# Self-attention of a decoder layer: input rows one body ahead, layer norm, residual and weight loads in other places

### What does this kernel compute?

```python
def _layernorm(x, axis=-1, eps=1e-05):
    m = jnp.mean(x, axis=axis, keepdims=True)
    v = jnp.var(x, axis=axis, keepdims=True)
    return (x - m) / jnp.sqrt(v + eps)

def _L0_attn_ref(hidden_states, w_qkv, w_out):
    ...
    qkv = hidden_states @ w_qkv
    ...
    q = jnp.concatenate([_apply_rope(q[..., :ROT], sin, cos), q[..., ROT:]], axis=-1)
    k = jnp.concatenate([_apply_rope(k[..., :ROT], sin, cos), k[..., ROT:]], axis=-1)
    ...
    scores = jnp.einsum('bhqd,bhkd->bhqk', q, k) / jnp.sqrt(jnp.float32(HD))
    causal = jnp.tril(jnp.ones((S, S), dtype=bool))[None, None]
    scores = jnp.where(causal, scores, NEG_INF)
    probs = jax.nn.softmax(scores, axis=-1)
    attn = jnp.einsum('bhqk,bhkd->bhqd', probs, v)
    attn = attn.transpose(0, 2, 1, 3).reshape(B, S, H)
    return attn @ w_out

x = x + _L0_attn_ref(_layernorm(x, axis=-1), L0_attn_w_qkv, L0_attn_w_out)
x = x + _L0_xattn_ref(_layernorm(x, axis=-1), ctx_1024, L0_xattn_Wq, L0_xattn_Wk, L0_xattn_Wv)
x = x + _L0_ffn_ref(_layernorm(x, axis=-1), L0_ffn_w_gate, L0_ffn_w_up, L0_ffn_w_down)
```

### What does the change do?

- SyncE: the input rows `x_in` of a sequence are loaded one body earlier, into the buffer that the layer norm has just left. The query and key weights for the fold are loaded in body 14 and not at the start of body 15.
- GpSimd: the reciprocal standard deviation follows step 1 of the body, not step 2; the last weight magnitudes are added in body 14.
- ScalarE: at the start only the first weight block is copied before the turned layer norm; blocks 1 to 3 follow it. The magnitudes of the last piece move from body 15 to the end of body 14.
- VectorE: both halves of the statistics stand in step 0 (before: in steps 1 and 2), the layer norm at the end of step 2 (before: in step 3, behind the reciprocal of the sums), and the second half of the residual between the two low parts of step 1 (before: behind both). In body -1 the split of weight block 2 moves from step 1 to step 2.
- TensorE: in the first body a projection waits for the high part of its weights, and for the low part only ahead of the products that read it.

```diff
--- before.py
+++ after.py
@@ -166,12 +166,11 @@
             body(-1)
             body(0)
             body(1)
-            with engine.Fori(1, B // 2 - 1) as j:
+            with engine.Fori(1, B // 2 - 2) as j:
                 body(2 * j, parity=0)
                 body(2 * j + 1, parity=1)
-            body(B - 2)
-            body(B - 1)
-            body(B)
+            for b in range(B - 4, B + 1):
+                body(b)
 
         @block.sync
         def _(sp):
@@ -207,26 +206,21 @@
             def body(b, parity=None):
                 p = b % 2 if parity is None else parity
                 static = parity is None
-                here, ahead, ahead2, before, before2 = (not static or 0 <= b + n < B for n in (0, 1, 2, -1, -2))
-                if here and ahead2:
-
-                    sp.wait_ge(y_ready, 2 * b + 2)
-                    sp.dma_start(x_in[p][:], token_rows(x_rows, b + 2)).then_inc(x_loaded[p], 16)
+                here, ahead, ahead3, before, before2 = (not static or 0 <= b + n < B for n in (0, 1, 3, -1, -2))
+                if ahead3:
+
+                    sp.wait_ge(y_ready, 2 * b + 4)
+                    sp.dma_start(x_in[1 - p][:], token_rows(x_rows, b + 3)).then_inc(x_loaded[1 - p], 16)
                 if here:
 
                     if before2:
                         sp.wait_ge(x1_ready, 2 * b - 2)
                     sp.dma_start(x_res[p][:], token_rows(x_rows, b)).then_inc(res_loaded[p], 16)
-                if static and b == B - 1:
-
-                    for n, w in enumerate((w_q, w_k)):
-                        sp.wait_ge(w_abs_ready, B - 1 + n)
-                        sp.dma_start(w_raw[n][:], w.rearrange("(c p) n -> p c n", p=128)).then_inc(next_w_loaded, 16)
-                if static and b in (B - 2, B - 1):
-
-                    sp.wait_ge(y_ready, 2 * b + 2)
-                    sp.wait_ge(x1_stored[p], 16)
-                    sp.dma_start(x_in[p][:], token_rows(x1, p)).then_inc(x_loaded[p], 16)
+                if static and b in (B - 3, B - 2):
+
+                    sp.wait_ge(y_ready, 2 * b + 4)
+                    sp.wait_ge(x1_stored[1 - p], 16)
+                    sp.dma_start(x_in[1 - p][:], token_rows(x1, 1 - p)).then_inc(x_loaded[1 - p], 16)
                 if ahead:
                     stack(b + 1, 0)
                 if ahead:
@@ -241,6 +235,11 @@
 
                     sp.wait_ge(x1_ready, 2 * b)
                     sp.dma_start(token_rows(x1, b - 1), x1_out[1 - p][:]).then_inc(x1_stored[1 - p], 16)
+                if static and b == B - 2:
+
+                    for n, w in enumerate((w_q, w_k)):
+                        sp.wait_ge(w_abs_ready, B - 1 + n)
+                        sp.dma_start(w_raw[n][:], w.rearrange("(c p) n -> p c n", p=128)).then_inc(next_w_loaded, 16)
                 if ahead:
                     stack(b + 1, 1)
 
@@ -307,10 +306,12 @@
                         normalise(4 * b + g, g % 2)
                     if g % 2 == 0 and ahead:
                         rope(b + 1, g + 1)
-                    if g == 2 and ahead2:
+                    if g == 1 and ahead2:
                         reciprocal_std(b + 2, p)
-                if here:
+                if here and not (static and b == B - 1):
                     add_magnitudes(b, p)
+                if static and b == B - 2:
+                    add_magnitudes(B - 1, 1 - p)
 
             whole_run(pool, body)
 
@@ -321,7 +322,6 @@
                 nc.scalar.copy(w_hi[n][:], w_raw[n % 2][:]).then_inc(w_hi_ready, 1)
 
             weights_high(0)
-            weights_high(1)
 
             def turn_y(b):
 
@@ -386,6 +386,7 @@
                 if ahead:
                     turn_y(b + 1)
                 if static and b == -1:
+                    weights_high(1)
                     weights_high(2)
                     weights_high(3)
                 for s in range(NG):
@@ -415,9 +416,9 @@
                         attended(4 * b + s - 1, s, (s - 1) % NG)
                     if here and not last and s < 3:
                         magnitudes(b, p, s)
-                    if last and s == 0:
+                    if static and b == B - 2 and s == 3:
                         for m in range(3):
-                            magnitudes(b, p, m)
+                            magnitudes(B - 1, 1 - p, m)
 
             whole_run(act, body)
 
@@ -429,10 +430,10 @@
                 nc.vector.tensor_tensor(w_lo[n][:], w_raw[n % 2][:], w_hi[n][:].bitcast(F32),
                                         ALU.subtract).then_inc(w_lo_ready, 1)
 
-            def statistics(b, p, halves=(0, 1)):
+            def statistics(b, p):
 
                 dve.wait_ge(x_loaded[p], 16 * (b // 2 + 1) if isinstance(b, int) else 8 * b + (16 - 8 * p))
-                for t in halves:
+                for t in range(2):
                     nc.vector.bn_stats(bn[:, t, :], x_in[p][:, t, :]).then_inc(bn_step, 1)
 
             def aggregate(p):
@@ -542,29 +543,29 @@
                         turn_probs(4 * b + s - 1, (s + 1) % 2, 3)
                     if here:
                         reciprocal_sums(4 * b + s, s % 2)
-                    if s == 3 and ahead2:
-                        layernorm(b + 2, p)
                     if s % 2 and ahead:
                         qk_low(b + 1, s - 1)
+                    if s == 1 and before:
+                        residual(b - 1, 1 - p, 1)
+                    if s % 2 and ahead:
                         qk_low(b + 1, s)
-                    if static and b == -1 and s == 1:
-                        split_weights(2)
                     if s % 2 == 0 and ahead:
                         rope(b + 1, s + 1)
+                    if static and b == -1 and s == 2:
+                        split_weights(2)
+                    if s == 0 and ahead2:
+                        statistics(b + 2, p)
+                        dve.wait_ge(bn_step, 2 * b + 6)
+                    if s == 0 and ahead2 and not prev:
+                        aggregate(p)
                     if static and b == B - 1 and s >= 2:
                         folded_low(2 * s - 3)
-                    if s == 1 and before:
-                        residual(b - 1, 1 - p, 1)
-                    if s in (1, 2) and ahead2:
-                        statistics(b + 2, p, (s - 1,))
-                    if s == 2 and ahead2:
-                        dve.wait_ge(bn_step, 2 * b + 6)
-                    if s == 2 and ahead2 and not prev:
-                        aggregate(p)
                     if prev:
                         attended(4 * b + s - 1, s, (s - 1) % NG)
-                    if s == 2 and ahead2 and prev:
+                    if s == 0 and ahead2 and prev:
                         aggregate(p)
+                    if s == 2 and ahead2:
+                        layernorm(b + 2, p)
                     if static and b == -1 and s == 2:
                         split_weights(3)
 
@@ -574,12 +575,13 @@
         def _(pe):
             mm = nc.tensor.matmul
 
-            def product(out, left, right, chunks, low_ready=None):
+            def product(out, left, right, chunks, left_low=None, right_low=None):
 
 
                 for k, (i, j) in enumerate([(0, 0), (1, 0), (0, 1)]):
-                    if k == 2 and low_ready is not None:
-                        pe.wait_ge(*low_ready)
+                    for low in ((), (left_low,), (right_low,))[k]:
+                        if low is not None:
+                            pe.wait_ge(*low)
                     for c in chunks:
                         last = mm(out, left[i](c), right[j](c), start=(c == 0 and k == 0),
                                   stop=(c == KC - 1 and k == 2))
@@ -597,21 +599,23 @@
                 first = c == 0 and n == 0
                 if first:
                     pe.wait_ge(yt_hi_ready, 2 * b + 2)
+                weight_low = None
                 if isinstance(b, int) and b == 0 and c == 0:
-                    pe.wait_ge(w_lo_ready, n + 1)
+                    pe.wait_ge(w_hi_ready, n + 1)
+                    weight_low = (w_lo_ready, n + 1)
                 last = product(work[c % 2][:, n * S:(n + 1) * S],
                                [lambda k, w=w: w[n][:, k, c * 128:(c + 1) * 128] for w in (w_hi, w_lo)],
                                [lambda k, r=r: r[:, k, :] for r in (yt_hi, yt_lo)], range(KC),
-                               (yt_lo_ready, 2 * b + 2) if first else None)
+                               weight_low, (yt_lo_ready, 2 * b + 2) if first else None)
                 if n == 1:
                     last.then_inc(qk_psum, 1)
 
-            def project_tokens(left, block, t, half):
+            def project_tokens(left, block, t, half, weight_low=None):
 
                 return product(work[1 - t][0:T, :],
                                [lambda k, r=r: r[:, k, t * T:(t + 1) * T] for r in left],
                                [lambda k, w=w: w[block][:, k, :] for w in (w_hi, w_lo)],
```

(8 more changed lines are left out.)

### Where does the old version spend its time?

The page is one execution under the profiler, slowest core; times in us unless marked ns, Lnnn a source line. Parts: engine busy times, 40 slices in busy tenths (PEclk is TensorE's granted clock), DMA queues, the critical chain, the costliest instruction groups (busy, mean ns, idle before and its releaser), DMA issues. The chain is left out here.

```text
span 1543.9 us, 29929 instructions
## 1 busy us (share of the span) xinstructions
PE 1412.4 (91%) x10322; PEld 1123.6 (73%) x10322; DVE 1045.2 (68%) x1986; ACT 785.3 (51%) x2035; POOL 671.0 (43%) x735
## 2 busy tenths in 40 slices
PE   5899999999999998858999999999999699999998
PEld 4788888888788886547989989899888255555553
DVE  5777777777777776336665556656664688898895
ACT  3555656665565566324333443333432476676764
POOL 3666666666666665225544555445542111111110
PEclk9999999999999999978999999999999899999999
DMA  6666666666666666275566555665552621211211
GB/s 200 158 158 157 156 149 155 155 155 156 155 155 155 155 150 163 85 203 140 173 190 205 158 156 179 194 193 153 166 171 64 221 74 61 76 67 61 82 61 42
DMA packets 110032, 220.32 MB, mean 143 GB/s; under 512 B 12496, under 2 KB 43712, under 8 KB 109984
## 3 DMA queue, kind: packets, MB, share of 16 engines
q1 hardware_dynamic: 109984, 219.70, 50.8%
HBM read 132.61 MB, written 28.31 MB: 104 GB/s over the span
## 5 line engine op out<-in xcount | busy, mean ns | idle before, releaser
L1059 POOL TENSOR_TENSOR ca_ctx_lo<-ca_ctx_raw,ca_ctx_hi 125x3072 fp32r<-125x3072 f32 x16 | 110.6, 6912 | 240.7 <-ACT ca_ctx_hi L1121 240.7
L349 ACT ACTIVATE sa_probs<-sa_scores,sa_neg_max 112x224 f32<-112x224 f32 x256 | 119.2, 466 | 161.5 <-DVE sa_neg_max L478 161.5
L282 POOL TENSOR_TENSOR sa_probs<-sa_probs,sa_rsums 112x896 f32<-112x896 f32 x64 | 114.3, 1787 | 96.1 <-DVE sa_rsums L483 96.1
L272 POOL TENSOR_TENSOR sa_swapped<-sa_swapped,sa_sin 128x448 f32<-128x448 f32 x64 | 75.6, 1182 | 153.2 <-DVE sa_swapped L466 153.1
L1316 PE MATMUL ca_bank<-ca_pt_hi,ca_ctx_hi 125*128 125x224 f32 x384 | 111.0, 289 | 30.3 <-DVE ca_pt_lo L1242 30.3
L487 DVE COPY sa_probs_t<-sa_turned 112x336 f32<-112x336 f32 x128 | 64.2, 502 | 104.3 <-PE sa_turned L668 104.3
L1594 ACT ACTIVATE ff_gate<-ff_gate_psum,ff_scale_gate 128x512 f32<-128x512 f32 x112 | 74.3, 688 | 102.4 <-PE ff_gate_psum L1791 94.9
L42 POOL TENSOR_TENSOR tile_tmp<-tile_mean_var,tile_newton 128x1 f32<-128x1 f32 x28 | 5.4, 192 | 271.0 <-DVE tile_mean_var L1638 260.5
L1791 PE MATMUL ff_gate_psum<-ff_gate_w,ff_y_t 128*128 128x512 bf16 x448 | 116.4, 383 | 4.4 <-DMA ff_up_w<-w_ternary 4.4
L1797 PE MATMUL ff_up_psum<-ff_up_w,ff_y_t 128*128 128x512 bf16 x448 | 115.9, 381 | 0.0
L1054 POOL TENSOR_TENSOR ca_ctx_t_lo<-ca_ctx_t_raw,ca_ctx_t_hi 128x3000 fp32r<-128x3000 f32 (+1 forms) x16 | 106.1, 6632 | 18.5 <-ACT ca_ctx_t_hi L1117 18.5
(11 more groups left out here) (181 smaller groups left out, 4467.4 us busy)
## 6 DMA issues: line engine op xcount, KB each, us to landing
sa_stacked<-sa_parts SPq DMA_DIRECT2D x512, 112.0 KB, 2.3
ca_ctx_t_raw<-in_context_t SPq DMA_DIRECT2D x16, 1500.0 KB, 14.4
ca_ctx_raw<-in_context SPq DMA_DIRECT2D x16, 1500.0 KB
sa_w_raw<-in_w_pieces SPq DMA_DIRECT2D x16, 768.0 KB, 5.2
ca_w_piece<-in_w_pieces SPq DMA_DIRECT2D x16, 768.0 KB, 10.2
x_in<-in_x SPq DMA_DIRECT2D x16, 448.0 KB, 3.9
sa_x_res<-in_x SPq DMA_DIRECT2D x16, 448.0 KB, 4.8
x<-sa_x_out SPq DMA_DIRECT2D x16, 448.0 KB, 5.8
```

The source lines that it names most:

```text
L272: nc.gpsimd.tensor_tensor(swapped[c % 2][:], swapped[c % 2][:], sin[:], ALU.mult).then_inc(rope_product, 1)
L282: nc.gpsimd.tensor_tensor(probs[gp][:, :, 0:2 * T], probs[gp][:, :, 0:2 * T], late, ALU.mult)
L349: nc.scalar.activation(probs[gp][:, h, 0:2 * T], scores[0:T, h, 0:2 * T], ACT.Exp, bias=neg_max[gp][:, G + h:G + h + 1], accum_out=sums[gp ...
L1059: nc.gpsimd.tensor_tensor(ctx_lo[:], ctx_raw[:], ctx_hi[:].bitcast(F32), ALU.subtract).then_inc(ctx_ready, 1)
```

### What were the times without the change?

| what | value |
|---|---|
| time, median of 3 runs | 1545.49 us (1544.51 to 1549.44) |
| the profiled execution, span | 1543.9 us |
| TensorE (PE) busy, whole span | 1412.4 us, 91% |
| VectorE (DVE) busy | 1045.2 us, 68% |
| ScalarE (ACT) busy | 785.3 us, 51% |
| GpSimd (POOL) busy | 671.0 us, 43% |
| self-attention, 200 to 500 us: PE busy in each 100 us | 95.03, 93.63, 94.36 us |
| the same stretch: DVE busy | 70.95, 73.29, 71.83 us |
| first 20 us, next 20 us: PE busy | 8.21, 14.00 us |

### What happened to the run time?

The kernel now needs 1.2% more time.

The changed kernel is slower: 1564.45 us (1561.42 to 1570.43, 6 runs) against 1547.74 us for the kernel before (6 runs). The ratio is 1.0118 with a 95% interval of 1.0094 to 1.0141. The profiled execution has a span of 1568.3 us, 24.4 us more than that of before. It is one of the two slowest of its six (1570.3 us), so sums read from its trace come out above the 16.7 us between the medians.

The account below looks back on a forecast made before the run. The prediction took TensorE to bound the self-attention: 1545.5 us, less 13 us over 14 full bodies (0.9 us each) and 7 us at the ends, gives 1525 us, with a range of 1504 to 1541 us.

Parts of the forecast that it names:

- Step 1: Full self-attention bodies: TensorE bounds them, and removing its waits for layer norm and residual saves up to 2.1 us a body.
- Step 2: VectorE in each body: the moved layer norm makes the maxima start 1.5 us later, half of its 3.12 us.
- Step 3: ScalarE's copy of the turned probabilities, slack 0.3 us: 1.2 of 2.1 us return as TensorE's wait, 0.9 us a body remain.
- Step 4: VectorE in each body: the second residual ahead of one low part removes TensorE's residual wait, 5.8 us over eight bodies.
- Step 5: Ends of the self-attention: TensorE's waits for swapped query and key, 4.7 us, and fold weights, 2.7 us, go: 7 us.
- The strongest way to a slower kernel: Maxima delayed by the full 3.12 us, 2.8 us a body back against 2.1 removed, end gains eaten: 1555 us; slower 0.05.

### Why was the prediction wrong?

The prediction was 1525 us, faster, with a range of 1504 to 1541 us; the kernel takes 1564.45 us, slower by 1.2%.

**The main cause.** The layer norm was moved ahead of the maxima of step 3 on VectorE, and the path that sets the length of a body runs through those maxima: maxima, exponentials on ScalarE, reciprocal of the sums, the low parts, the low part of the turned layer norm that TensorE's next projection reads. With the layer norm alone put back behind the reciprocal and everything else kept, the kernel took 1525.11 us, 39.3 us less (the kernel before took 1546.83 us beside it, and 1547.74 us beside the changed kernel). In each body the move put 2.68 us in front of the maxima and took 0.67 us away behind the reciprocal, and a body grew from 37.7 to 39.7 us.

**Step 1, TensorE bounds the body, and moving the layer norm and the residual takes away its two waits, 2.1 us a body: this is the step that failed.** The wait of 1.4 us for the layer norm did go, and the body grew nevertheless. In a body at full clock TensorE now waits 3.8 us: 2.0 us for ScalarE's first copy of the turned probabilities, 1.0 us for the low part of the turned layer norm, 0.6 us for the residual and 0.2 us for ScalarE's second copy. The wait was where TensorE met the end of VectorE's chain; taking the layer norm out of that place made the chain only 0.67 us shorter there. Behind the reciprocal GpSimd normalises the probabilities, and the VectorE operation that stands there takes longer whichever it is: in the kernel before the layer norm took 3.12 us there and the two low parts behind it 1.15 us; after the change the low parts stood there and took 2.92 us, behind a wait of 0.59 us for ScalarE. With the layer norm put back, reciprocal to low part of the turned layer norm took 3.74 us, against 3.94 us without it. The length of what stands there does count: in bodies of the kernel before in which the layer norm took 2.33 and not 3.12 us, the body took 36.9 and not 37.7 us. But leaving the place was worth little, and the prediction had booked it as 1.4 us to win. That TensorE's work is the floor of the body was not wrong: with the layer norm put back, its waits were 1.0 us a body and not 2.1 us, and the body was 1.2 us shorter than before.

**Step 2, the maxima start 1.5 us later, half of the layer norm: too small, 2.68 us.** The estimate rested on the statistics leaving that place, which with the layer norm back in step 3 lets the maxima start 0.41 us sooner than before, and on GpSimd holding the layer norm up less in its new place. There it takes longer: the two operations took 3.61 us there, 3.12 us in the old place and 1.00 us at the start of the kernel, where GpSimd is idle. With GpSimd's two rotary operations of that moment cut to one column, which leaves out the rest of that product, they took 1.67 us, the body fell by the same 1.97 us, and the kernel took 1544.81 us, 19.6 us less than the changed one. So about half of the 39.3 us comes from those two GpSimd operations, and the other half from the place itself, with the 1.67 us that are left there. The Trainium skill, "SBUF — State Buffer", section "Who interferes with whom", says that a VectorE instruction in a mode that uses both of its ports, which `tensor_scalar` can enter, or one with two inputs in SBUF beside a GpSimd instruction that reads SBUF, contends with GpSimd for a shared port pair under an exclusive lock, so that the one that issues second is fully blocked for the length of the other. The durations agree in kind: 1.00, 1.67 and 3.61 us for the same two operations beside an idle GpSimd, one full GpSimd operation of 0.94 us (and two of one column), and three full ones. Not all follow from the order of issue: in the kernel before, the layer norm began 0.09 us ahead of GpSimd's normalisation and still took 3.12 us.

**Step 3, of 2.1 us a body 1.2 come back by a slack of 0.3 us at ScalarE's copy: right in kind, wrong in size.** A wait for ScalarE's copies came up as forecast, but at the first of the two, which before had ended at 334.52 us and was needed at 335.12 us. The delay of 2.68 us less that slack of 0.6 us is about the 2.0 us that TensorE waits there; at the second copy, the one with 0.3 us, it waits 0.2 us. The slack is the smaller error: the gain that was set against the delay was not there. A delay of the maxima went into the body one for one: bodies in which the layer norm took 2.60 and not 3.62 us were 1.03 us shorter. The body's change is then 2.68 - 0.67 = 2.0 us slower, where the prediction had 0.9 us faster; over 14 bodies that is 28 us lost, of which the trace, with some shorter bodies in it, shows 26 us (620.87 - 66.87 us between the first and the last of 15 layer norms after the start, against 600.80 - 72.88 us before). The medians differ by 16.7 us only: the traced execution, 1570.3 us, is one of the two slowest of six that run from 1561.42 to 1570.43 us, and what shortens the others is not on record.

**Step 4, the residual earlier, 0.7 us a body: nearly nothing.** TensorE's wait for it fell from 0.73 to 0.57 us. The low part that still stands ahead of the residual waits 0.59 us for ScalarE and then takes 1.65 us, while GpSimd normalises.

**Step 5, 7 us at the ends: near in the number, half wrong in the working.** The edits of the two ends alone made the kernel 5.2 us faster (ratio 0.9963, interval 0.9950 to 0.9976). The start has no part in it: the wait for the swapped query and key shrank from 4.7 to 2.9 us there, a new wait of 1.4 us for the low weights came up, and the next sequence began at 40.92 us, not earlier than the 39.88 us of before. The 4.7 us forecast there were not gained. The end, with 2.7 us forecast, is 3.3 us shorter in the traces. What makes up the rest of the 5.2 us is not shown, so the nearness is in part luck.

**The strongest way to a slower kernel, 1555 us,** was the right mechanism, the full layer norm in front of the maxima, and even it was too mild. It had a chance of 5%, because the sum set the delay against a gain that was read from a list of waits and not from the order of the engine that caused them.

**TensorE's clock is no part of it.** In some bodies the granted clock was 0.55 over the 3.8 us behind the 2 us wait, between the levels of 1.2 and 2.4 GHz; in others it stayed at 1.00. A body without and one with the lower clock took 39.66 and 39.69 us; TensorE was busy 1.2 us longer in the second and waited 1.2 us less.

**What the rest of the reorder is worth.** The kernel with the layer norm back in step 3 is 21.7 us faster than the one before. A body there takes 36.5 us, 1.2 us less: the maxima of step 3 start 0.41 us sooner, since the statistics are no longer ahead of them, and the layer norm takes 2.34 us and not 3.12 us. Only the first is the reorder's for certain: three bodies of the kernel before, outside its loop, have a layer norm of 2.33 us too, and two of them, whose length can be read, take 36.9 us. Fourteen times 1.2 us and the 5.2 us of the ends make 22 us. That this is the figure of the prediction is chance; it reached it by another path.

Not settled: why the layer norm takes 2.34 us in that kernel and 3.12 us in the one before. GpSimd does the same normalisation beside it in both. Where the layer norm is short it starts 0.16 to 0.17 us ahead of that (329.43 and 329.60 us with the layer norm back in step 3, 72.88 and 73.04 us in the kernel before, outside its loop); where it is long, 0.09 us ahead (336.78 and 336.87 us, inside the loop). No run separates this.

### To carry to other kernels

A wait of the busiest engine tells where it meets another engine's chain, not what that chain would be worth without the operation it waited for: before moving the operation, follow the in-order engine that holds it from end to end, and see what will stand in its old place and what it will push back in the new one. Here the layer norm cost almost nothing beside GpSimd's normalisation, because the low parts that took its place were slowed there instead; in front of the maxima that release the long chain, each microsecond of it counted in full. The check costs one line: move only that operation back.

### What was new of the hardware?

- Two layer norm operations of 112 x 512 in fp32 took 1.00, 1.67, 2.34, 2.60, 3.12 or 3.61 us, 1.00 us beside an idle GpSimd and 3.61 us beside three of its operations; 2.34 and 3.12 us stood beside the same work. GpSimd was slowed too: in the kernel with the layer norm back in step 3 its normalisation of 448 columns took 2.19 us, and 0.94 us a step earlier.
- A granted TensorE clock of 0.55 over 3.8 us cost nothing measurable, 39.69 against 39.66 us a body, where another engine set the pace.
